# A new order of ScalarE's and VectorE's work within an attention item

## The chip, the cores and the metric

The kernel runs on one core of a Trainium2 chip. The metric is the device time of one execution in microseconds; the median of the runs counts. The engines are TensorE (PE in the profile), VectorE (DVE), ScalarE (ACT), GpSimd (POOL) and SyncE (SP). Each has its own program, and they wait for one another by semaphores alone.

## What is computed

`x` has 2 sequences of 1024 tokens of width 256, in float32. A cross attention to 77 context rows, a feed-forward block with ternary weights and a second cross attention come first. Then there are six layers of local attention and a gated feed-forward; the change lies in their attention:

```python
def attn_layer(x, Wqkv, qs, ksc, Wo):            # x: shift_tokens(x), width 256
    q, k, v = jnp.split(x @ Wqkv, 3, -1)         # 16 heads of 64 each
    q = l2norm(q) * qs
    k = l2norm(k) * ksc
    q = q * cos * scale + rotate_half(q) * sin * scale
    k = k * cos * inv + rotate_half(k) * sin * inv
    out = local_attention(q, k, v)               # windows of 64: own window and the one before
    return out @ Wo
for i in range(6):
    x = attn_layer(shift_tokens(x), ...) + x
    x = ffn_layer(shift_tokens(x), ...) + x
```

The norm of `l2norm` is a sum of squares over each head's 64 values; `local_attention` is a masked softmax over 128 keys for each query.

## The kernel before

The stream of tokens stays in SBUF. An attention item is one tile of 128 tokens of one sequence, so a layer has 16 items, which alternate between the two sequences. All four engines run the same list of items, each with a hand-written order inside `step(previous, item, following, second)`, and the order of instructions in a `step` is the order in which that engine issues them. In the step of `item`, its scores, softmax and values are made, beside the projections, norms and rotation of `following`, the turned rows of `second` and the output projection of `previous`. In a layer's last step there is no `following`; work of the feed-forward block comes in its place. 15 of the 16 steps of a layer have a `following`, and only those get another order of instructions.

PSUM has three double banks. `pairs[0]` holds the query and then the key projection of `following`, and later its turned queries; `pairs[1]` and `pairs[2]` hold the scores of the two halves (8 heads each), then the turned probabilities, then the values.

TensorE's order in a step: query projection of `following` (`query_or_key(0)`), turning of the item's keys (`turn_k`, line 1905, `ident,rot`), first value projection, turned rows of `second`, scores of both halves (lines 1946, 1947), key projection (`query_or_key(1)`), turning of half 0's probabilities (line 1905, `ident,probs`), second value projection, values of half 0 (lines 1962, 1964), turning of half 1's probabilities, half of the previous item's output projection (lines 1911 to 1913), values of half 1, turning of the following item's queries (`turn_q`, line 1905, `ident,rot`), the rest of the output projection, turning of the output. `turn_k` waits for `normed[1]`, `turn_q` for `normed[0]` and for the keys' cosine product, which frees `pairs[0]`.

VectorE per step: `times_sin` (lines 1424, 1426) and `times_cos` (line 1435) of the following queries, `lower_scores` of half 0 (maximum, line 1461, and subtraction into `probs`, line 1464), `sum_squares` of the queries (reduction, line 1450, and floor, line 1453), `split_xT`, `lower_scores` of half 1, sine, sums and cosine of the following keys, then `values_out`, `add_output` and `split_oT`. `times_sin` and `sum_squares` wait for ScalarE's `squared`.

ScalarE per step: squares of the following queries (line 1670), copy of the keys, copy of values, copy of the turned rows, `exponentials` of half 0 (line 1719), `keep_past` (line 1714), `seed_norms(0)` (logarithm, line 1679, and exponential, line 1681), squares of the following keys, `copy_probsT` of half 0 (line 1724), exponential and copy of half 1, copy of values (line 1688), `seed_norms(1)`, copy of the queries (line 1702), leading part of the turned output. `seed_norms(i)` waits for the floored sums.

GpSimd turns seeds into inverse norms and finishes the rotation. Its order for each item:

```python
add_rotated(0, seq, this)
pool.wait_ge(seeded[0][seq], this)
refine_norms(0, seq, norms_before)
scale_by_norms(0, seq, this, norms)
pool.wait_ge(seeded[1][seq], this)
refine_norms(1, seq, norms_before)
...
    add_rotated(1, seq, this)
scale_by_norms(1, seq, this, norms)
```

`refine_norms` is four small instructions (lines 1297 to 1303) that wait for each other, `add_rotated` is line 1308, `scale_by_norms` line 1315.

Of the kernel before, what the change touches and what calls it, by code (L numbers as in the profile page):

```python
# [934 lines left out]
def local_layers(nc, stream, ident, early, attn_w, ffn_w, rope_tables, depth, kept, out):  # L935
# [12 lines left out]
    with counters, ctx:  # L948
# [458 lines left out]
        def _(dve):  # L1407
# [9 lines left out]
            def times_sin(i, item, last, pair=pairs[0]):  # L1417

                product = pair[:, :, :].rearrange("p b (h d) -> p (b h) d", d=HD)
                sin = layer_tables[:, 2 * i + 1, bass.ds(item.t, 1), :]  # L1420
                dve.wait_ge(squared[i][item.seq], item.this)
                if last:
                    dve.wait_ge(rotated[i][last.seq], last.this)
                dve.tensor_tensor(sin_part[i][:, :, 0:ROT], product[:, :, ROT:HD],  # L1424
                                  sin[:, :, 0:ROT].to_broadcast([P, HEADS, ROT]), ALU.mult)
                dve.tensor_tensor(sin_part[i][:, :, ROT:HD], product[:, :, 0:ROT],
                                  sin[:, :, ROT:HD].to_broadcast([P, HEADS, ROT]), ALU.mult)

            def times_cos(i, item, last, pair=pairs[0]):

                product = pair[:, :, :].rearrange("p b (h d) -> p (b h) d", d=HD)
                cos = layer_tables[:, 2 * i, bass.ds(item.t, 1), :]
                if last:
                    dve.wait_ge((qT_ready, kT_ready)[i][last.seq], last.this)
                dve.tensor_tensor(rot[i][:], product, cos.to_broadcast([P, HEADS, HD]), ALU.mult)\  # L1435
                    .then_inc(cos_done[i][item.seq], 1)
# [6 lines left out]
            def sum_squares(i, item, squares=sq):  # L1443


                seq, cols = item.seq, slice(i * HEADS, (i + 1) * HEADS)
                s = sums[seq][:, cols]
                dve.wait_ge(squared[i][seq], item.this)
                dve.wait_ge(norm_step[i][seq], item.before * NORM_OPS)
                dve.tensor_reduce(s, squares, AXIS_X, ALU.add).then_inc(summed[i][seq], 1)  # L1450
                dve.wait_ge(summed[i][seq], item.this)
                dve.wait_ge(normed[i][seq], item.before)
                dve.tensor_tensor(s, s, smallest[:], ALU.max).then_inc(floored_sums[i][seq], 1)

            def lower_scores(item, half, last):

                seq = item.seq
                cols = slice(half * HALF, (half + 1) * HALF)
                scores = pairs[1 + half][:, :, :].rearrange("p b (i k) -> p (b i) k", k=P)
                dve.wait_ge(scores_ready[half][seq], item.this)  # L1460
                dve.tensor_reduce(top[:, cols], scores, AXIS_X, ALU.max).then_inc(top_ready[half][seq], 1)  # L1461
                dve.wait_ge(top_ready[half][seq], item.this)
                dve.wait_ge(probsT_ready[half][1 - seq], last)
                dve.tensor_tensor(probs[:, half], scores, top[:, cols].rearrange("p (h o) -> p h o", o=1)  # L1464
                                  .to_broadcast([P, HALF, P]), ALU.subtract).then_inc(lowered[half][seq], 1)
# [53 lines left out]
            def run_layer(layer, final):  # L1519
# [32 lines left out]
                def step(previous, item, following, second):  # L1552
                    last = item.before if item.seq == 0 else item.this
                    if not following:
                        statistics(layer_tiles, layer_tiles + 1)
                        normalise(layer_tiles, layer_tiles + 1)
                    if following:
                        times_sin(0, following, item)
                        times_cos(0, following, item)
                    lower_scores(item, 0, last)  # L1560
                    if following:
                        sum_squares(0, following)
                    if second:
                        split_xT(second)
                    if not following:
                        split_xnT(layer_tiles + 1, first_xnT)
                    lower_scores(item, 1, last)
                    if following:
                        times_sin(1, following, item)
                        sum_squares(1, following)  # L1570
                        times_cos(1, following, item)
                    if not following:
                        second_tile = (layer_tiles + 1)
                        statistics(second_tile, (layer_tiles + 2))
                        normalise(second_tile, (layer_tiles + 2))
                    values_out(item, last)
                    if previous:
                        add_output(previous)
                    split_oT(item)

                def split_xnT(this, source):
                    dve.wait_ge(xnT_copied, this)

                    dve.tensor_tensor(x_lo[:], source, x_hi[:].bitcast(F32), ALU.subtract).then_inc(xnT_split, 1)  # L1584
# [64 lines left out]
        def _(act):  # L1649
# [62 lines left out]
            def keep_past(item):  # L1712
                act.wait_ge(scores_ready[1][item.seq], item.this)
                act.activation(kT[item.seq][:, :, P:P + WINDOW], kT[item.seq][:, :, WINDOW:P], ACT.Copy)\
                    .then_inc(past_kept[item.seq], 1)
# [5 lines left out]
            def copy_probsT(item, half, last):  # L1721
                act.wait_ge(probsT_ready[half][item.seq], item.this)
                act.wait_ge(o_ready[half][1 - item.seq], last)
                act.activation(probsT[half].rearrange("p i n -> p (i n)"),  # L1724
                               pairs[1 + half][:, :, :].rearrange("p b n -> p (b n)"), ACT.Copy)\
                    .then_inc(probsT_copied[half][item.seq], 1)
# [27 lines left out]
            def run_layer(layer, final):  # L1754
# [22 lines left out]
                def step(previous, item, following, second):  # L1777
                    seq, this = item.seq, item.this
                    last = item.before if seq == 0 else this
                    if not following:  # L1780
                        split_pieces = (layer * 3 + 3)
                    if previous and following:
                        square(0, following, item)
                    copy_kT(item)
                    if not following:

                        act.wait_ge(ffn_w_loaded, (layer + 1) * DMA)
                        act.activation(w1_hi_cols[:, :], fw[:, 0:W1_COLS], ACT.Copy).then_inc(w1_hi_done, 1)
                        scaled_xnT(first_xn_bank, layer_tiles, layer_tiles + 1, first_xnT)
                        leading_xnT(layer_tiles, layer_tiles + 1, first_xnT)  # L1790
                    if following:
                        copy_values(0, following)
                    if second:
                        copy_xT(second)
                    exponentials(item, 0)
                    if following:
                        keep_past(item)
                    if following:
                        seed_norms(0, following)
                        square(1, following, item)  # L1800
                    copy_probsT(item, 0, last)
                    exponentials(item, 1)
                    copy_probsT(item, 1, last)
                    if not following:
                        keep_past(item)
                        act.wait_ge(w1_lo_done, split_pieces)
                        act.activation(w2_hi_cols[:, :], w2_cols, ACT.Copy).then_inc(w2_hi_done, 1)
                    if following:
                        copy_values(1, following)
                        seed_norms(1, following)  # L1810
                        copy_qT(following, item)
                    act.wait_ge(oT_ready[seq], this)
                    if previous:
                        act.wait_ge(y_ready[previous.seq], previous.this)
                    act.activation(oT_hi[:].rearrange("p c n -> p (c n)"),
                                   pairs[1][:, :, :].rearrange("p b n -> p (b n)"), ACT.Copy)\
                        .then_inc(oT_copied[seq], 1)
                    if following:
                        mix_values(following)
# [518 lines left out]
```

## Time and profile before

| what | value |
|---|---|
| median of 3 runs | 3170.23 us (3169.7 to 3172.63) |
| the profiled execution | 3171.47 us, span 3169.7 us |
| busy share of the span | PE 94%, VectorE 70%, ScalarE 54%, GpSimd 41% |
| one layer's attention (440 to 760.5 us) | PE 311.5 us busy of 320.5, VectorE 236.1, ScalarE 174.4, GpSimd 159.3 |
| instructions | 76747 |

The span is the profiled execution's time between its first and last instruction; about 1.8 us lie around it. The busy shares are means over stages of different kinds. In a timeline row the first number is the start, the second the duration; a bracket at the end says how long the engine idled before and what ended that.

### The profile page before, as it was taken

To read this page: it belongs to the slowest core of one execution; us is meant where nothing else is said; L and a number is where in the kernel's file an instruction comes from. 1 tells how busy PE (TensorE), PEld (TensorE's weight loads), DVE (VectorE), ACT (ScalarE), POOL (GpSimd) and SP (SyncE) were. 2 spreads that over 40 slices of the span, in tenths; PEclk is the share of its full clock that TensorE was granted. 3 is DMA by queue.
4 is the path that set the end of the run, shared out by engine and by line. 5 is a ranking of instruction groups with operands and counts; after the bars stand their busy time and mean duration, and the time that the engine had idled before them with its cause. 6 is when DMAs were issued, how large, how long until landed. Compare 5 with 4: busy or idle time off the path is not lost.

```text
span 3169.7 us, 76747 instructions
## 1 busy us (share of the span) xinstructions
PE 2992.1 (94%) x31034; PEld 2616.3 (83%) x31034; DVE 2204.6 (70%) x3496; ACT 1726.9 (54%) x2719; POOL 1309.4 (41%) x1665
## 2 busy tenths in 40 slices
PE   7867969999999999999999999999999999999999
PEld 6646858888988888988888988879888889888889
DVE  6685757776577776677775677775677765777765
ACT  4565545555555555555555555555555555555554
POOL 1022344544344544254443344453345443445440
PEclk9998989999999999999999999999999999999999
DMA  3100010001110002110002200012100011100011
GB/s 136 41 1 6 17 52 21 20 19 53 56 49 20 19 22 61 46 50 20 19 20 75 61 21 20 19 41 61 55 21 19 20 53 55 49 20 19 22 35 51
DMA packets 84410, 115.80 MB, mean 37 GB/s; under 512 B 12876, under 2 KB 70746, under 8 KB 80730
## 3 DMA queue, kind: packets, MB, share of 16 engines
q1 hardware_dynamic: 71130, 67.98, 7.1%
q10 hardware_dynamic: 12928, 42.91, 5.3%
q8 instruction: 247, 4.05, 0.5%
q14 instruction: 105, 0.86, 0.1%
HBM read 55.93 MB, written 4.19 MB: 19 GB/s over the span
## 4 chain that ended last, share of the span: by engine, by line
PE 56%; DVE 16%; issue 6%; ACT 4%; POOL 3%; SPq 1%; DMA 1%; DVEq 0%; ACTq 0%; POOLq 0%
PE pair L1905 11%; DVE top L1461 7%; PE pair L2010 4%; PE pair L2012 4%; PE pair L2011 4%; DVE probs L1464 3%; DVE sums L1450 3%; PE pair L1962 3%; ACT probs L1719 3%; PE pair L1889 3%; PE pair L1891 3%; PE pair L1890 3%; PE pair L1946 3%; PE small L1911 3%; PE small L1913 3%
## 5 line engine op out<-in xcount | busy, mean ns | idle before, releaser
L1308 POOL TENSOR_TENSOR rot<-rot,sin_part 128x1024 f32<-128x1024 f32 x186 | 443.3, 2383 | 445.1 <-DVE rot L1435 445.1
L1719 ACT ACTIVATE probs<-probs 128x1024 f32<-128x1024 f32 x192 | 203.3, 1059 | 320.2 <-DVE probs L1464 320.2
L1315 POOL TENSOR_TENSOR rot<-rot,inverse 128x1024 f32<-128x1024 f32 x192 | 365.9, 1906 | 21.3 <-POOL rot L1308 0.4
L2010 PE MATMUL pair<-x_hi,w_hi 128*114 128x256 f32 (+1 forms) x1152 | 330.4, 287 | 4.7 <-DVE x_lo L1584 4.7
L2012 PE MATMUL pair<-x_hi,w_lo 128*114 128x256 f32 (+1 forms) x1152 | 324.9, 282 | 0.0
L2011 PE MATMUL pair<-x_lo,w_hi 128*114 128x256 f32 (+1 forms) x1152 | 323.9, 281 | 0.0
L1889 PE MATMUL pair<-wqkv_hi,x_hi 128*128 128x512 f32 x720 | 300.2, 417 | 2.4 <-DVE x_lo L1491 2.4
L1891 PE MATMUL pair<-wqkv_hi,x_lo 128*128 128x512 f32 x720 | 283.5, 394 | 0.0
L1890 PE MATMUL pair<-wqkv_lo,x_hi 128*128 128x512 f32 x720 | 281.6, 391 | 0.0
L1670 ACT ACTIVATE work<-pair 128x1024 f32<-128x1024 f32 x186 | 189.3, 1018 | 166.2 <-PE pair L1891 165.9
L1461 DVE TENSOR_REDUCE top<-pair 128x8 f32<-128x1024 f32 x192 | 234.1, 1219 | 54.6 <-PE pair L1947 54.6
L1724 ACT ACTIVATE probsT<-pair 128x1024 f32<-128x1024 f32 x192 | 196.6, 1024 | 123.5 <-PE pair L1905 123.5
L1297 POOL TENSOR_TENSOR newton<-inverse 128x16 f32<-128x16 f32 x192 | 47.5, 247 | 516.6 <-ACT inverse L1681 516.6
L1962 PEld LDWEIGHTS pair<-V,probsT 128*64 128x64 f32 x3072 | 193.7, 138 | 73.5 <-issue 52.9
L1962 PE MATMUL pair<-V,probsT 128*64 128x65 f32 x3072 | 217.9, 224 | 23.4 <-ACT probsT L1724 23.4
L1464 DVE TENSOR_TENSOR probs<-pair,top 128x1024 f32<-128x1024 f32 x192 | 235.1, 1224 | 6.6
L1435 DVE TENSOR_TENSOR rot<-pair,layer_tables 128x1024 f32<-128x1024 f32 x192 | 233.4, 1216 | 0.0
L1911 PE MATMUL small<-wo_hi,oT_hi 128*128 128x256 f32 x768 | 229.7, 299 | 0.0
L1424 DVE TENSOR_TENSOR sin_part<-pair,layer_tables 128x512 f32<-128x512 f32 x192 | 131.7, 686 | 139.7 <-ACT work L1670 139.7
L1850 ACT ACTIVATE work<-pair,fw 114x256 f32<-114x256 f32 (+1 forms) x288 | 133.0, 470 | 173.1 <-PE pair L2012 173.1
L1905 PE MATMUL pair<-ident,probs 128*128 128x128 f32 x1536 | 204.5, 276 | 23.7 <-ACT probs L1719 14.3
L1450 DVE TENSOR_REDUCE sums<-work 128x16 f32<-128x1024 f32 x186 | 224.8, 1208 | 0.0
(264 smaller groups left out, 9079.6 us busy)
## 6 DMA issues: line engine op xcount, KB each, us to landing
V<-V ACTq DMA_DIRECT2D x96, 260.0 KB, 2.9
probs<-in_attn_w SPq DMA_DIRECT2D x30, 512.0 KB, 3.5
fw<-in_ffn_w ACTq DMA_DIRECT2D x6, 2140.0 KB, 9.2
xs<-stream SPq DMA_DIRECT2D x192, 64.0 KB
xs<-stream SPq DMA_DIRECT2D x192, 63.5 KB
attn_rest<-in_attn_w SPq DMA_DIRECT2D x6, 1152.0 KB, 5.3
layer_tables<-in_rope SPq DMA_DIRECT2D x6, 1024.0 KB, 5.8
bit_raw<-in_bit_w SPq DMA_DIRECT2D x3, 1024.0 KB, 6.9
```

The source lines that it names most:

```text
L1308: pool.tensor_tensor(rot[i][:], rot[i][:], sin_part[i][:], ALU.add).then_inc(rotated[i][seq], 1)
L1315: pool.tensor_tensor(rot[i][:], rot[i][:], inv.to_broadcast([P, HEADS, HD]), ALU.mult)\
L1461: dve.tensor_reduce(top[:, cols], scores, AXIS_X, ALU.max).then_inc(top_ready[half][seq], 1)
L1464: dve.tensor_tensor(probs[:, half], scores, top[:, cols].rearrange("p (h o) -> p h o", o=1) .to_broadcast([P, HALF, P]), ALU.subtract).the ...
L1889: mm(out, hi[:, c, :], w_hi[:, c, :], start=(c == 0), stop=False)
L1890: mm(out, hi[:, c, :], w_lo[:, c, :], start=False, stop=False)
L1891: final = mm(out, lo[:, c, :], w_hi[:, c, :], start=False, stop=(c == KC - 1))
L1905: final = tr(pairs[g][:, c // 4, (c % 4) * P:(c % 4 + 1) * P], rows[:, c * P:(c + 1) * P], ident[:])
L1962: mm(out[0:WINDOW, :], probsT[half][:, at, 0:WINDOW], V[seq][1 - b][:, head, :], start=True, stop=True)
L2010: mm(out, w1_hi[:, c, at:at + n], x_hi[:, c, :, :], start=(c == 0), stop=False)
L2011: mm(out, w1_hi[:, c, at:at + n], x_lo[:, c, :, :], start=False, stop=False)
L2012: last = mm(out, w1_lo[:, c, at:at + n], x_hi[:, c, :, :], start=False, stop=(c == KC - 1))
```

## The change

On VectorE the lowering of half 1 comes right after that of half 0, ahead of the sums of the queries' squares and the residual of the turned rows; and the keys' cosine product comes ahead of the sums of the keys' squares. On ScalarE the copy of half 0's turned probabilities and the exponential of half 1 come ahead of seed 0 and of the key squares. Nothing is added or left out, and TensorE, GpSimd and SyncE keep their orders. In a step without `following` the order comes out as it was.

```diff
                     lower_scores(item, 0, last)
+                    if not following:
+                        split_xnT(layer_tiles + 1, first_xnT)
+                    lower_scores(item, 1, last)
                     if following:
                         sum_squares(0, following)
                     if second:
                         split_xT(second)
-                    if not following:
-                        split_xnT(layer_tiles + 1, first_xnT)
-                    lower_scores(item, 1, last)
                     if following:
                         times_sin(1, following, item)
+                        times_cos(1, following, item)
                         sum_squares(1, following)
-                        times_cos(1, following, item)
...
                     exponentials(item, 0)
                     if following:
                         keep_past(item)
+                    copy_probsT(item, 0, last)
+                    exponentials(item, 1)
                     if following:
                         seed_norms(0, following)
                         square(1, following, item)
-                    copy_probsT(item, 0, last)
-                    exponentials(item, 1)
                     copy_probsT(item, 1, last)
```

## Rows read from the trace of the kernel before

**Rows 1.** The page's first part: busy us (share of the span) and instructions of each engine.

```profile
PE 2992.1 (94%) x31034; PEld 2616.3 (83%) x31034; DVE 2204.6 (70%) x3496; ACT 1726.9 (54%) x2719; POOL 1309.4 (41%) x1665
```

**Rows 2.** Busy us by engine (instructions), granted clock and DMA, layer 0's attention.

```profile
440.00:760.50 320.50, 311.52 (x3550) 266.51 (x3548) 236.14 (x314) 174.42 (x257) 159.33 (x186) 1.00 0.11 27
```

**Rows 3.** Timeline of PE: start us, us, engine, line, operation, tiles, idle before.

```profile
445.24 1.07 PE L1905 MATMUL pair<-ident,rot 128*128 128x128 f32 x8 [0.99 <-POOL rot L1315]
...
697.95 1.04 PE L1905 MATMUL pair<-ident,rot 128*128 128x128 f32 x8
...
705.69 1.03 PE L1905 MATMUL pair<-ident,probs 128*128 128x128 f32 x8
...
708.31 0.24 PE L1962 MATMUL pair<-V,probsT 128*64 128x65 f32 x1 [0.21 <-ACT probsT L1724]
...
709.58 1.09 PE L1905 MATMUL pair<-ident,probs 128*128 128x128 f32 x8
...
711.97 0.27 PE L1962 MATMUL pair<-V,probsT 128*64 128x65 f32 x1
...
713.05 1.09 PE L1905 MATMUL pair<-ident,rot 128*128 128x128 f32 x8
...
719.03 1.03 PE L1905 MATMUL pair<-ident,rot 128*128 128x128 f32 x8
...
760.60 1.06 PE L1905 MATMUL pair<-ident,rot 128*128 128x128 f32 x8 [1.84 <-POOL rot L1315]
```

**Rows 4.** Timeline of ACT over the same item.

```profile
698.15 1.02 ACT L1670 ACTIVATE work<-pair 128x1024 f32<-128x1024 f32 x1 [1.75 <-PE pair L1891]
...
704.41 1.06 ACT L1719 ACTIVATE probs<-probs 128x1024 f32<-128x1024 f32 x1 [3.14 <-DVE probs L1464]
...
705.37 0.61 ACT L1714 ACTIVATE kT<-kT 128x512 f32<-128x512 f32 x1
...
705.89 0.20 ACT L1679 ACTIVATE inverse<-sums 128x16 f32<-128x16 f32 x1
...
706.25 1.01 ACT L1670 ACTIVATE work<-pair 128x1024 f32<-128x1024 f32 x1
...
710.71 1.03 ACT L1724 ACTIVATE probsT<-pair 128x1024 f32<-128x1024 f32 x1 [1.18 <-PE pair L1905]
...
711.63 0.59 ACT L1688 ACTIVATE V<-small 128x512 f32<-128x512 f32 x1
...
712.11 0.22 ACT L1679 ACTIVATE inverse<-sums 128x16 f32<-128x16 f32 x1
...
712.36 0.22 ACT L1681 ACTIVATE inverse<-inverse 128x16 f32<-128x16 f32 x1
```

**Rows 5.** Timeline of DVE over the same item.

```profile
699.21 0.69 DVE L1424 TENSOR_TENSOR sin_part<-pair,layer_tables 128x512 f32<-128x512 f32 x1 [1.55 <-ACT work L1670]
...
707.21 1.22 DVE L1464 TENSOR_TENSOR probs<-pair,top 128x1024 f32<-128x1024 f32 x1
...
708.35 0.68 DVE L1424 TENSOR_TENSOR sin_part<-pair,layer_tables 128x512 f32<-128x512 f32 x1
...
709.55 1.21 DVE L1450 TENSOR_REDUCE sums<-work 128x16 f32<-128x1024 f32 x1
...
710.79 0.18 DVE L1453 TENSOR_TENSOR sums<-sums,smallest 128x16 f32<-128x16 f32 x1
...
710.88 1.22 DVE L1435 TENSOR_TENSOR rot<-pair,layer_tables 128x1024 f32<-128x1024 f32 x1
```

**Rows 6.** Timeline of POOL over the same item.

```profile
706.42 0.22 POOL L1297 TENSOR_TENSOR newton<-inverse 128x16 f32<-128x16 f32 x1 [2.34 <-ACT inverse L1681]
...
707.62 1.91 POOL L1315 TENSOR_TENSOR rot<-rot,inverse 128x1024 f32<-128x1024 f32 x1
...
712.65 0.22 POOL L1297 TENSOR_TENSOR newton<-inverse 128x16 f32<-128x16 f32 x1 [3.12 <-ACT inverse L1681]
...
716.26 1.91 POOL L1315 TENSOR_TENSOR rot<-rot,inverse 128x1024 f32<-128x1024 f32 x1
```

## The prediction

> **What bounds the kernel now.** I read the page's first part, then one layer's attention as a window, then the timelines of the four engines over one item in the middle of layer 1 (0-based), and last the first and the last turning of the keys in layer 0. The page says that TensorE is busy for 94% of the span [rows 1], and the window that it is busy for 311.5 of 320.5 us of a layer's attention at full granted clock [rows 2]. That looks like an engine at its limit, but the reader should look for the loop behind it. TensorE turns the keys of one item at 697.95 and those of the next at 719.03, an interval of 21.08 us [rows 3]. The second turning needs the next item's normalised keys, which GpSimd finishes at 716.26 + 1.91 = 718.17 [rows 6]. Where TensorE does wait for GpSimd (at 445.24 and 760.60) it starts 0.14 us after that end, so here the keys are 719.03 - 718.17 - 0.14 = 0.72 us early. The loop "keys turned, scores, softmax and squares, seeds, GpSimd, keys turned" thus takes 20.36 us and TensorE's own order 21.08. A thing that lengthens the loop by under 0.72 costs nothing; everything above is paid once an interval.
>
> There are 15 such intervals a layer. From the first to the last turning of layer 0 it is 760.60 - 445.24 = 315.36 us [rows 3], also where the first interval is shorter. The other five layers read 315.5 to 315.8 in the same view (96 turnings of keys in all); the six sum to 1893.3 us.
>
> **What the change removes on TensorE.** The first values product waits 0.21 us for the copy of half 0's turned probabilities (708.31), which stands behind two seeds and the key squares. The turning of half 1's probabilities comes 1.27 us after the first values product, where the same pair of steps at 711.97 and 713.05 takes 1.08 [rows 3]: 0.19 us of waiting for half 1's exponential. The copy can now follow the shift of the kept keys: it starts when the first turning is done, 705.69 + 1.13 = 706.82 (1.13 is turning to copy at 709.58 and 710.71 [rows 3, 4]), and the values product could start some 0.3 us earlier. Both waits together are worth 0.5 us an interval at most, if nothing else comes in.
>
> **What it puts in their place.** I carry the same item through the new order, with start-to-start distances of before. TensorE's path from keys turned to probabilities turned is unchanged, 697.95 to 705.69.
> - ScalarE: copy of half 0 at 706.82; 0.92 later (710.71 to 711.63) the exponential of half 1, 707.74. VectorE has lowered half 1 by then: both lowerings now follow each other, so the second ends one reduction with its floor (709.55 to 710.88, 1.33) and a short residual earlier than 707.21 + 1.22 = 708.43, near 706.8 [rows 5]. The exponential is followed after 0.96 (704.41 to 705.37) by the two steps of seed 0, 708.70, and after 0.36 (705.89 to 706.25) by the key squares, 709.06 instead of 706.25 [rows 4]. Seed 0's own sums are there by about 708.1.
> - VectorE: squares to sine products takes 1.06 (698.15 to 699.21 [rows 4, 5]), so the keys' sine products start at 710.12 instead of 708.35. The engine has nothing to put into that gap, as it has lowered, summed and split already. The pair of sine products takes 1.20 (708.35 to 709.55), then comes the cosine product at 711.32, then, 1.14 later (707.21 to 708.35, an instruction of the same length), the keys' reduction at 712.46 instead of 709.55, the floor 1.24 later at 713.70, done at 713.88 [rows 5].
> - ScalarE: seed 1 was held by its own queue at 712.11, 1.14 after its sums were done (710.79 + 0.18 = 710.97). Now it waits for them: 713.93 with 0.05 for the hand-over. Its second step is 0.25 later, 714.18, GpSimd's first step 0.29 after that (712.36 to 712.65), 714.47 instead of 712.65 [rows 4 to 6]: 1.82 us late.
> - GpSimd: nothing is moved there, but the wait for seed 1 stands ahead of the addition of the keys' sine part and of their scaling. These three go as one: 712.65 to 718.17, 5.52 us [rows 6]. They now end at 719.99 (714.47 + 5.52), and the keys can be turned at 720.13.
>
> The delay is made up of 1.77 for the late squares (710.12 for 708.35) and 1.14 for the cosine product put before the reduction, less the 1.09 that seed 1 used to lie idle. The new interval is 720.13 - 697.95 = 22.18; I take 22.17 by the sum of the steps. It is closed: in the next item everything from the turning of the keys on is shifted alike, and what doesn't hang on it (query projection, its squares, sine and cosine) is early.
>
> **Side paths.** The queries' turning needs the keys' cosine product done, 711.32 + 1.22 = 712.54, and the scaled queries: seed 0 second step 708.93, GpSimd 709.23, four small steps 1.20 and 1.91 to 712.34 (706.42, 707.62 [rows 6]). TensorE would come there at about 712.5 instead of 713.05, so this wait is near nothing. The reciprocals now stand behind the floor, 713.80 instead of about 713.2; the turning of the output may wait 0.5 us. All this lies in TensorE's order, which has 22.17 - 20.6 = 1.6 us to spare by then. The DMA issue of the mixed values and SP's loads keep their places and cover. The first item of a layer has no previous one, but the same distance, 445.24 to the next keys done, so it counts like the others. The last item and the feed-forward stages execute the order of before.
>
> **The sum.** 90 intervals of 22.17 are 1995.3 us; less 1893.3 this is 102.0 us more. The profiled execution took 3171.5 us (its span 3169.7), so 3273.5, and 1.2 less, 3272, against the median of 3170.2. The unseen parts are the hand-over of 0.05 (0 to 0.15) and whether each start-to-start distance holds with another neighbour; I allow -0.2 to +0.2 an interval, 18 us either way, 3254 to 3290.
>
> **A rule and the trace.** Of 320.5 us in a layer's attention, VectorE is busy for 236 and GpSimd for 159 [rows 2]; neither is near full, and still they would set the interval. The Trainium skill (Perfetto Trace Analysis, Identifying the Most-Contended Engine) says to take the engine with the highest occupancy as the bound and work on that one first, and its next section to find the gaps on it and make what they wait for start sooner. By that rule the two waits removed are what counts, and the sum would be rival 1's.
>
> **Rivals.**
> 1. Faster: the two waits go and the loop stays hidden. The gain is 0.5 x 90 = 45 us, 3125 us. For it speaks that both waits are in the rows; against it, that the loop of 20.36 may then grow by only 0.24 before it is longer than the 20.6 that TensorE would need. It decides where seed 1 is late by less than 0.75 us (beyond that the kernel is no faster than before); I find 1.82. The rule above supports it. Chance 0.05.
> 2. Little or nothing: the delay reaches only about 0.7 us, because the squares aren't held up (for example if the exponential of half 1 found its place before the copy was ready). Then 3170, at most +6. In-order issue on ScalarE speaks against it. Chance 0.03.
> 3. Half the loss: VectorE's reduction or the seed comes earlier than I sum, 1.2 us late in place of 1.82, interval 21.55: (1939.5 - 1893.3) = +46, 3216. Chance 0.07.
> 4. More: the idle time before the keys lowers TensorE's clock. At a mean granted clock of 0.95 in attention the unchanged path of 7.74 us becomes 8.15, the interval 22.6, +139 us, 3309. The clock stays 1.00 over a whole layer in which TensorE idles for 9 us in all and waits of 1 to 1.8 us occur [rows 2, 3]; intervals with one wait of 1 us more are not far from that. Chance 0.07. The Trainium skill (TensorE: Matmul & The Clock Gate, Part 1) has the clock halved when the engine has gone idle, and its section on transposes has them not counted as busy as products are; by that rule a wait followed by eight transposes would be the place for it.
>
> The forecast itself has 0.78. The range is 3240 to 3295, the allowance above and a little of rival 3's side. A measurement here tells a change from none at about 0.2%. Faster 0.05, same 0.03, slower 0.92.
>
> **What the changed profile would show.** Key turnings 22.17 us apart, with a wait of about 1 us for GpSimd's scaling before nearly each one, where the trace of before has it at a layer's ends [rows 3]; GpSimd's first step after seed 1 16.5 us after the turning of the keys instead of 14.7; the two waits at the values product and the second turning gone or small; VectorE idle about 1.7 us ahead of the keys' sine products, released by the squares; a ScalarE wait for the floor ahead of seed 1; granted clock still 1.00. I am wrong if the intervals stay at 21.1 or below, or if the wait before the keys is found but is for something else than GpSimd.

## The result, and the profile after

The changed kernel takes 3271.24 us (median; 3270.09 to 3273.14) against 3171.43 us of the kernel before on the same chip: a ratio of 1.0316, 95% interval 1.0303 to 1.0329, some 100 us more. The profiled execution is 3270.09 us with a span of 3268.3. I had said 3272.

The page's first part hardly tells: every engine does the same work, and each share falls by one to three points because the span is longer. It answers to [rows 1].

```profile
PE 3027.1 (93%) x31026; PEld 2621.3 (80%) x31034; DVE 2188.7 (67%) x3496; ACT 1735.9 (53%) x2719; POOL 1307.2 (40%) x1665
```

The window over layer 0's attention answers to [rows 2]. It is 337 us long instead of 320.5 (from the first turning of the keys to the last it is 331.61 us instead of 315.36), PE idles for 21 us of it instead of 9, and the granted clock (third number from the end) is still 1.00.

```profile
440.00:777.00 337.00, 316.05 (x3556) 266.05 (x3555) 235.91 (x319) 175.69 (x257) 159.11 (x190) 1.00 0.11 28
```

The timeline of PE over one item in the middle of the layer answers to [rows 3] (start us, us, engine, line, operation, tiles; idle before and its releaser).

```profile
709.38 1.09 PE L1905 MATMUL pair<-ident,rot 128*128 128x128 f32 x8 [0.73 <-POOL rot L1315]
...
717.20 1.04 PE L1905 MATMUL pair<-ident,probs 128*128 128x128 f32 x8
...
720.63 1.09 PE L1905 MATMUL pair<-ident,probs 128*128 128x128 f32 x8
...
724.15 1.09 PE L1905 MATMUL pair<-ident,rot 128*128 128x128 f32 x8
...
726.86 1.09 PE L1905 MATMUL pair<-ident,attn_rest 128*128 128x128 f32 x8 [0.19 <-DVE attn_rest L1482]
...
731.45 1.09 PE L1905 MATMUL pair<-ident,rot 128*128 128x128 f32 x8 [0.74 <-POOL rot L1315]
```

Two things stand here together. The distance between the two turnings of probabilities has fallen from 3.89 us to 3.43: the intended gain is there, 0.46 us. And the keys' turning waits 0.73 us for GpSimd where it never waited inside a layer before; the next keys come 22.07 us after the last ones, not 21.08.

The bracket shows less than the whole delay, because it counts from the modelled end of the product before it. From start to start, the distances between the turnings shown are 7.82, 3.43, 3.52, 2.71 and 4.59 us. Before they were 7.74, 3.89, 3.47, 2.35 and 3.63 [rows 3], with the output's turning of before at

```profile
715.40 1.03 PE L1905 MATMUL pair<-ident,attn_rest 128*128 128x128 f32 x8
```

So 0.46 us is gained between the turnings of probabilities, 0.36 is lost ahead of the output's turning and 0.96 ahead of the keys', and the small rest is 0.13.

The same stretch on ScalarE, VectorE and GpSimd, one fence for each (they answer to [rows 4], [rows 5] and [rows 6]):

```profile
718.27 1.03 ACT L1724 ACTIVATE probsT<-pair 128x1024 f32<-128x1024 f32 x1 [0.78 <-PE pair L1905]
719.19 1.05 ACT L1719 ACTIVATE probs<-probs 128x1024 f32<-128x1024 f32 x1
720.14 0.21 ACT L1679 ACTIVATE inverse<-sums 128x16 f32<-128x16 f32 x1
...
720.50 1.01 ACT L1670 ACTIVATE work<-pair 128x1024 f32<-128x1024 f32 x1
...
725.33 0.22 ACT L1679 ACTIVATE inverse<-sums 128x16 f32<-128x16 f32 x1 [2.06 <-DVE sums L1453]
725.58 0.22 ACT L1681 ACTIVATE inverse<-inverse 128x16 f32<-128x16 f32 x1
```

```profile
721.54 0.69 DVE L1424 TENSOR_TENSOR sin_part<-pair,layer_tables 128x512 f32<-128x512 f32 x1 [1.60 <-ACT work L1670]
...
722.74 1.22 DVE L1435 TENSOR_TENSOR rot<-pair,layer_tables 128x1024 f32<-128x1024 f32 x1
723.88 1.21 DVE L1450 TENSOR_REDUCE sums<-work 128x16 f32<-128x1024 f32 x1
725.12 0.18 DVE L1453 TENSOR_TENSOR sums<-sums,smallest 128x16 f32<-128x16 f32 x1
```

```profile
725.87 0.22 POOL L1297 TENSOR_TENSOR newton<-inverse 128x16 f32<-128x16 f32 x1 [2.10 <-ACT inverse L1681]
...
729.49 1.91 POOL L1315 TENSOR_TENSOR rot<-rot,inverse 128x1024 f32<-128x1024 f32 x1
```

Counted from the turning of the keys, the key squares start at 11.12 us (before: 8.30), the floor of the keys' sums at 15.74 (12.84), GpSimd's first step after seed 1 at 16.49 (14.70), and the keys are scaled at 22.02 (20.22). The bracket at seed 1 is the step to look at: the seed used to be held by its own queue when its sums were long done, and now it waits 2.06 us for them.

### The profile page after: what moved, and what is told of

It reads as the page before. It is cut to its first block, busy times and chain, and to the rows that moved or that the text cites. A ratio compares the mean times of both kernels' runs of the same rounds, so it can differ in the third digit from the quotient of the medians.

```text
span 3268.3 us, 76739 instructions
## 1 busy us (share of the span) xinstructions
PE 3027.1 (93%) x31026; PEld 2621.3 (80%) x31034; DVE 2188.7 (67%) x3496; ACT 1735.9 (53%) x2719; POOL 1307.2 (40%) x1665
## 4 chain that ended last, share of the span: by engine, by line
PE 44%; POOL 16%; DVE 10%; ACT 9%; issue 7%; SPq 1%; DMA 1%; DVEq 0%; ACTq 0%; POOLq 0%
POOL rot L1308 7%; PE pair L1905 6%; POOL rot L1315 6%; PE pair L1946 5%; PE pair L2010 4%; PE pair L2012 4%; PE pair L2011 4%; PE pair L1889 3%; DVE rot L1435 3%; DVE sums L1450 3%; ACT probs L1719 3%; ACT work L1670 3%; PE pair L1890 3%; PE pair L1891 3%; DVE sin_part L1426 2%
## 5 line engine op out<-in xcount | busy, mean ns | idle before, releaser
L1905 PE MATMUL pair<-ident,rot 128*128 128x128 f32 x1536 | 212.5, 282 | 87.4 <-POOL rot L1315 87.3
L1905 PEld LDWEIGHTS pair<-ident,rot 128*128 128x128 f32 x1536 | 167.8, 142 | 133.3 <-POOL rot L1315 94.1
L1496 DVE TENSOR_TENSOR oT_lo<-pair,oT_hi 128x1024 fp32r<-128x1024 f32 x96 | 117.6, 1225 | 187.1 <-ACT oT_hi L1815 187.1
```

Source lines behind the costliest of these rows:

```text
L1905: final = tr(pairs[g][:, c // 4, (c % 4) * P:(c % 4 + 1) * P], rows[:, c * P:(c + 1) * P], ident[:])
```

## The experiments

The interval below is the distance between the ends of two scalings of keys (line 1315, every second of 192 such rows), its mean over the 90 intervals. It is 21.04 us before and 22.10 after. Each ratio is to runs of the kernel before on the same chip; these medians lie between 3170.8 and 3171.8 us.

| kernel | median us | ratio to before (95%) | interval us |
|---|---|---|---|
| the change | 3271.2 | 1.0316 (1.0303 to 1.0329) | 22.10 |
| the swap of cosine and sums alone | 3172.1 | 1.0001 (0.9992 to 1.0011) | 21.04 |
| ScalarE's half alone | 3318.7 | 1.0459 (1.0442 to 1.0476) | 22.64 |
| VectorE's half alone | 3424.9 | 1.0799 (1.0783 to 1.0815) | 23.84 |
| the change without the swap | 3242.8 | 1.0225 (1.0208 to 1.0242) | 21.83 |
| the change, early addition | 3283.8 | 1.0356 (1.0342 to 1.0370) | 22.29 |
| the same, no floor of the keys' sums | 3169.5 | 0.9996 (0.9986 to 1.0005) | 20.99 |
| the same, floor with one input | 3285.6 | 1.0360 (1.0344 to 1.0375) | 22.28 |
| before, early addition | 3165.1 | 0.9980 (0.9971 to 0.9989) | 20.97 |
| before, residual later | 3157.8 | 0.9956 (0.9943 to 0.9968) | 20.86 |
| the same, kept keys later | 3147.4 | 0.9922 (0.9908 to 0.9935) | 20.75 |
| the same, early addition | 3139.0 | 0.9896 (0.9881 to 0.9911) | 20.66 |

The theory under test is the loop: the keys' late seed makes GpSimd late and TensorE waits. The rivals were that one half or one edit carries the loss, and that the new order costs TensorE time for itself.

**The swap alone.** The kernel before, with

```diff
                         times_sin(1, following, item)
+                        times_cos(1, following, item)
                         sum_squares(1, following)
-                        times_cos(1, following, item)
```

> The kernel before with one of the edits alone: the keys' cosine product ahead of the keys' sums on VectorE. Loop theory: the sums end 1.14 us later, at 712.10 in the item read, and seed 1 starts at 712.11 anyway, so it is at most 0.05 us late, inside the slack of 0.72: interval 21.1, time 3171 (within 0.2%). Rival, the swap itself makes the loss (its 1.14 us goes straight to seed 1): interval 21.5 and about 3209.

3172.1 us, no difference. The floor starts 1.1 us later in the item (13.97 us after the turning of the keys, not 12.84), and the seed behind it still stands in its old place in ScalarE's queue. An edit that adds 1.14 us to the loop's sum in the changed kernel is free in the kernel before, since the seed idled for as long.

**ScalarE's half alone.** In `step` of the kernel before:

```diff
+                    copy_probsT(item, 0, last)
+                    exponentials(item, 1)
                     if following:
                         seed_norms(0, following)
                         square(1, following, item)
-                    copy_probsT(item, 0, last)
-                    exponentials(item, 1)
```

> ScalarE's half of the change alone, VectorE as before. Loop theory: half 1's exponential waits for VectorE's old place of the lowering (708.47), seed 0 and the key squares follow at 709.8, sine 710.85, sums 712.05, cosine done 714.6; the queries' turning waits for that cosine product, 1.6 us later than before, and TensorE's own order passes it on: interval 22.7, 3320 us, more than the whole change. Rival, the loss belongs to VectorE's half: 3171.

3318.7 us, interval 22.64, as the loop theory has it. The timeline of PE shows the place it named, the turning of the queries:

```profile
713.54 1.09 PE L1905 MATMUL pair<-ident,rot 128*128 128x128 f32 x8 [1.47 <-DVE rot L1435]
```

**VectorE's half alone.** The VectorE part of the diff, ScalarE as before.

> VectorE's half of the change alone, ScalarE as before. Loop theory: seed 0 stands ahead of the copy of half 0 and waits for sums that now come 2.4 us later; the copy of half 0 moves from 707.15 to 709.4, the exponential of half 1 to 710.3, and TensorE's values and second turning with them: interval 22.95, 3340 us. Rival, the loss belongs to ScalarE's half: 3171.

Right in kind, wrong in size: 3424.9 us, 85 above what I said, interval 23.84 for 22.95. The copy of half 0 is late as expected, and PE waits 2.44 us for it:

```profile
718.54 0.34 PE L1962 MATMUL pair<-V,probsT 128*64 128x65 f32 x1 [2.44 <-ACT probsT L1724]
```

But then the clock falls. The windows before, around and after this wait (busy us by engine, then the granted clock, third from the end):

```profile
710.00:715.00 5.00, 5.00 (x58) 4.21 (x47) 4.93 (x5) 1.58 (x2) 2.06 (x1) 1.00 0.06 17
715.00:720.00 5.00, 2.56 (x32) 2.05 (x32) 3.86 (x7) 3.20 (x5) 2.79 (x5) 0.83 0.02 5
720.00:725.00 5.00, 5.00 (x67) 4.68 (x64) 1.49 (x4) 1.83 (x4) 0.66 (x3) 0.83 0.00 0
```

The values products behind the wait come 0.11 us apart where they come 0.06 apart in the kernel before. The distances between the turnings of the keys alternate between 24.6 and 23.2 us. Two in a row as windows:

```profile
705.93:730.54 24.61, 22.17 (x240) 19.29 (x239) 15.78 (x21) 11.49 (x17) 10.29 (x12) 0.93 0.08 18
730.54:753.69 23.15, 20.69 (x240) 17.88 (x239) 15.78 (x21) 11.48 (x17) 10.28 (x12) 1.00 0.08 19
```

PE idles for 2.4 to 2.5 us in both, and only the granted clock differs, 0.93 and 1.00. So 23.2 is near the sum that I had made, and some 1.4 us in every second interval is what the lower clock costs. So rival 4 of the prediction exists in this kernel, after a wait of 2.4 us in each item; with waits of 0.73 us, in the change, the clock stays at 1.00 in the middle of a layer. The two halves alone cost 147 and 253 us, together 100: each half makes the other's instruction wait, and the pair doesn't.

**The change without the swap.** The changed kernel, sums of the key squares ahead of the cosine product again.

> The changed kernel with the keys' sums back ahead of the cosine product. Loop theory: seed 1 is then on time for GpSimd (0.7 us late), but the cosine product ends 1.33 us later, at 713.9, and the queries' turning, output projection, output turning and query projection stand behind it on TensorE: interval 22.0, 3256 us, little better than 3271. The waits before the keys' turning vanish and stand before the queries' turning. Rival, the swap made the loss: 3171.

3242.8 us, interval 21.83 (22.0 expected). The wait has moved to the queries' turning, as said:

```profile
721.66 1.09 PE L1905 MATMUL pair<-ident,rot 128*128 128x128 f32 x8 [1.13 <-DVE rot L1435]
```

So without the swap TensorE waits for the cosine product, with it for GpSimd, and the swap makes 28 us of the 100. The other 71 us stand with the late key squares, which both kernels have in common and ScalarE's half has too; no run moves the key squares alone.

**GpSimd's addition ahead of its wait.** In the changed kernel:

```diff
                         scale_by_norms(0, seq, this, norms)
+                        if seq or adds_first_keys:
+                            add_rotated(1, seq, this)
                         pool.wait_ge(seeded[1][seq], this)
                         refine_norms(1, seq, norms_before)
-                        if seq or adds_first_keys:
-                            add_rotated(1, seq, this)
```

> The changed kernel, and GpSimd adds the keys' sine part (2.38 us) before it waits for seed 1 instead of behind it. Loop theory: that takes about 1.9 us off the keys' loop, which ends at about 20.2; what is left is a second loop, keys' floor, then the reciprocals and the output's scaling, output turning, query projection, keys' turning, of 21.1 to 21.2. Interval 21.15, 3172 to 3185 us. Rival, the changed order costs TensorE time for itself, with GpSimd only the last to be waited for: 3271. Rival, the intended gain is free once GpSimd is out of the way: 3125 to 3135.

Neither: 3283.8 us, 12 more than the changed kernel and 100 off what I expected. The addition runs early, and something new stands on VectorE. First VectorE's timeline, then GpSimd's, then PE's:

```profile
726.18 1.21 DVE L1450 TENSOR_REDUCE sums<-work 128x16 f32<-128x1024 f32 x1
727.43 1.33 DVE L1453 TENSOR_TENSOR sums<-sums,smallest 128x16 f32<-128x16 f32 x1
```

```profile
726.35 2.38 POOL L1308 TENSOR_TENSOR rot<-rot,sin_part 128x1024 f32<-128x1024 f32 x1 [0.26 <-DVE rot L1435]
```

```profile
730.32 1.09 PE L1905 MATMUL pair<-ident,attn_rest 128*128 128x128 f32 x8 [1.34 <-DVE attn_rest L1482]
```

The floor, a maximum of 16 values with a constant tile, takes 1.33 us instead of 0.18, and ends at 728.76, 0.03 us after GpSimd's addition (728.73). The reduction before it, with one SBUF input, isn't longer while the addition runs. All 90 floors of this run that start inside an addition take 1.30 to 1.35 us and end 0.03 to 0.04 us behind it; the other 102 take 0.17 to 0.18. No semaphore makes the one wait for the other, so the engines hold each other up in a second way besides the semaphores named at the start. Everything behind the floor (reciprocals, output scaling, turning of the output) is 1.15 us late, and this was the very loop that I expected to be next. Two more runs of the changed kernel with the early addition test it.

With the floor of the keys' sums left out (16 values in each item; seed 1 waits for `summed`):

```diff
-                dve.tensor_tensor(s, s, smallest[:], ALU.max).then_inc(floored_sums[i][seq], 1)
+                if i == 0:
+                    dve.tensor_tensor(s, s, smallest[:], ALU.max).then_inc(floored_sums[i][seq], 1)
```

> The changed kernel with GpSimd's early addition (3284 us), and the floor of the keys' sums (16 values, the maximum with 1e-24) left out; seed 1 waits for the sums themselves. In the run with the early addition that floor took 1.33 us in place of 0.18, from inside GpSimd's addition to 0.03 us behind its end. Theory of a collision: VectorE's instruction with two SBUF inputs can't run while GpSimd's addition does; without the floor about 1.3 us go out of the loop that sets the interval, which falls from 22.3 to 21.0: 3170 to 3180 us. Rival, the loop theory missed another wait of about 1.1 us on TensorE's own order, and the long floor only fills idle time: 3265 to 3284.

3169.5 us, interval 20.99: 114 us go with an instruction that takes 0.18 us when nothing is in its way. This run also bears out the loop theory for the change: with GpSimd's part shortened and the collision gone, the new order costs nothing. It gains nothing either. The two turnings of probabilities are 3.43 us apart as in the change, but the output's turning comes 2.66 us after the queries' instead of 2.35, with a wait for VectorE, whose reciprocals now stand behind the sums of the keys:

```profile
714.62 1.09 PE L1906 MATMUL pair<-ident,attn_rest 128*128 128x128 f32 x8 [0.15 <-DVE attn_rest L1483]
```

So freeing GpSimd uncovers a second wait, on VectorE's side. With the floor as tensor_scalar:

```diff
-                dve.tensor_tensor(s, s, smallest[:], ALU.max).then_inc(floored_sums[i][seq], 1)
+                dve.tensor_scalar(s, s, 1e-24, None, ALU.max).then_inc(floored_sums[i][seq], 1)
```

> As the run with the early addition, with the floors written as tensor_scalar (one SBUF input and an immediate) in place of tensor_tensor with two SBUF inputs. Theory of a collision in its narrow form, two SBUF inputs alone are what collides: the keys' floor falls back to about 0.2 us and the time to 3175 to 3190. In its wide form (the Trainium skill, GPSIMD Engine Reference, has instructions of a 2-port mode contend as well): the floor still takes about 1.3 us and the time stays 3284.

3285.6 us, no difference to the two-input form: the wide form holds. In VectorE's timeline and then GpSimd's:

```profile
730.00 1.33 DVE L1453 TENSOR_SCALAR sums<-sums 128x16 f32<-128x16 f32 x1
```

```profile
728.92 2.37 POOL L1308 TENSOR_TENSOR rot<-rot,sin_part 128x1024 f32<-128x1024 f32 x1 [0.27 <-DVE rot L1435]
```

**The same addition in the kernel before**, as control.

> The control: the same move on GpSimd in the kernel before. Loop theory: the keys are ready about 0.6 us earlier, which TensorE doesn't need inside a layer; only a layer's last turning, which waits 1.84 us now, gains 0.6: 6 x 0.6 is 4 us, 3167 us (0.1%). Rival, GpSimd's order is worth time by itself: 3120 or less.

3165.1 us, 6.7 us less (4 expected). Inside a layer TensorE's turnings keep their 21.1 us; the gain is at the layers' ends, where the wait before the last turning of the keys is 0.90 us instead of 1.84 [rows 3]:

```profile
757.76 1.06 PE L1905 MATMUL pair<-ident,rot 128*128 128x128 f32 x8 [0.90 <-POOL rot L1315]
```

Six times 0.94 are 5.6 us; I had taken 0.6 for each.

**Two small moves in the kernel before.** First the residual of the turned rows behind the lowering of half 1:

```diff
                         sum_squares(0, following)
-                    if second:
-                        split_xT(second)
...
                     lower_scores(item, 1, last)
+                    if second:
+                        split_xT(second)
```

> The kernel before with one move on VectorE: the residual of the turned rows (0.33 us) goes behind the lowering of half 1. Loop theory: in before TensorE's own order sets the interval and the wait for half 1's exponential is real, so the second turning comes 0.19 us earlier and the interval falls to 20.9: 17 us less, 3154. Rival, TensorE's waits before the second turning are hidden by something else: 3171.

3157.8 us, interval 20.86: 14 us less, where I expected 17. Then also on ScalarE:

```diff
-                    if following:
-                        keep_past(item)
                     if following:
                         seed_norms(0, following)
                         square(1, following, item)
                     copy_probsT(item, 0, last)
                     exponentials(item, 1)
+                    if following:
+                        keep_past(item)
```

> As the run before it, and ScalarE shifts the kept keys (0.52 us) behind half 1's exponential instead of ahead of seed 0. Loop theory: seed 0, the key squares and the copy of half 0 come 0.1 to 0.5 us earlier and none of them later, so both waits of TensorE shrink and the keys' loop is shorter too: interval 20.8, 30 us less than before, 3141. Rival as before: 3171.

3147.4 us, interval 20.75: 24 us less, where I expected 30. In the trace of this kernel the two turnings of probabilities are 3.58 us apart (3.89 before, 3.43 in the change):

```profile
703.62 1.03 PE L1905 MATMUL pair<-ident,probs 128*128 128x128 f32 x8
...
707.20 1.09 PE L1905 MATMUL pair<-ident,probs 128*128 128x128 f32 x8
```

So two thirds of the change's gain are to be had without its loss. And with GpSimd's early addition, which here comes after the floor:

> The kernel before with the three moves that gained alone: the residual of the turned rows behind the lowering of half 1, the kept keys' shift behind half 1's exponential (3147 together), and GpSimd's early addition (3165 alone). The addition starts after the keys' cosine product, when the floor is done already, so nothing collides. Both gains add: 3147 less 6, 3141 us, 1.0% under before. Rival, the early addition gains nothing once TensorE's own order is shorter: 3147; collision theory against me: if the addition meets the floor, 3200 and more.

3139.0 us, a ratio of 0.9896 (0.9881 to 0.9911): 32 us under the kernel before, 132 under the changed one.

## Why the prediction was right, and where its steps were off

**The bound.** The loop through GpSimd with 0.72 us to spare was the right thing to look for. With the hand-over of 0.05 us that the change shows in the middle of a layer, the spare time was 0.81 us: the keys come 1.79 us late, and 1.79 - 0.81 is 0.98, where the item read grew by 0.99. The swap alone stays inside the spare time and costs nothing; the changed kernel exceeds it and pays in every interval.

**The removed waits.** 0.5 us at most was the estimate, 0.46 us is the fall in the distance of the two turnings. Rival 1 took this gain as the result; it is in the trace and is lost again before the keys.

**The new places, step by step.** By my sum, counted from the turning of the keys: key squares 11.11, floor 15.75, GpSimd 16.52, keys scaled 22.04. Measured: 11.12, 15.74, 16.49, 22.02. Inside these, two terms were off against each other: turning of keys to turning of probabilities takes 7.82 us, not 7.74, and the copy follows that turning after 1.07, not 1.13. The hand-over from GpSimd to TensorE was oversized: 0.05 us (731.40 to 731.45) where I took 0.14 from a layer's ends. So a middle interval is 22.04 instead of 22.17.

**The same for all 90.** This step failed in size. The last interval of a layer is 22.53 us in layer 1, not 22.1: in that step TensorE makes the masks as whole 128 x 512 products ahead of each half's scores, so that in layer 0 the turning of probabilities comes 8.34 us after the keys' and not 7.82; the kernel before hid most of that (21.21 for 21.12), and the loop now holds it. In layers 1 and 4 the second interval is 22.75, with a granted clock of 0.92 in the window from 936 to 945 us in layer 1. The mean is 22.10, so the intervals carry 1989.1 - 1893.2 = 96 us of the span's 98.6; I had 102. The other 2.8 us lie between the layers' attention, which I had costed at nothing: the five stretches from a layer's last keys to the next layer's first sum to 2.4 us more, the one after the last layer is 1.2 longer, the start 0.8 shorter. What stands there is the wait of a layer's last turning of keys, 3.54 us where it was 1.84 [rows 3], and a lower clock behind it. The windows of the changed kernel at the end of layer 0's attention:

```profile
766.00:776.00 10.00, 6.36 (x76) 5.72 (x73) 7.70 (x15) 4.00 (x7) 7.37 (x10) 1.00 0.22 50
776.00:781.00 5.00, 4.90 (x38) 4.04 (x42) 0.90 (x3) 3.39 (x2) 1.79 (x5) 0.66 0.47 189
```

In the 5 us behind the last turning of the keys the clock is 0.50 to 0.67 in all six layers, and 1.00 in all six in the kernel before, where the wait is 1.84. The stretches between the layers differ (from 0.1 less to 1.2 more), and the start has nothing to do with the change: over the kernels of this case the first turning of the keys comes anywhere from 443.1 to 446.8 us. That the clock is the cause of the 2.8 us is my reading, not shown by a run.

That 3272 lies within 1 us of the result is in part luck. The intervals came out 6.2 us below my sum and the stretches between the layers 2.8 above it, and the median lay 1.2 us above the profiled execution where I had taken 1.2 below.

**Side paths.** The output's turning waits 0.19 to 0.24 us by its brackets and comes 0.36 us later from start to start, not 0.5; the queries' turning shows no wait. The wait before the keys is 0.73 us by its bracket, I had said about 1.

**The rule and the trace.** The page's shares still name TensorE as the most contended engine, with 93% for its products and 80% for its weight loads. The rule of the Trainium skill (Perfetto Trace Analysis, Identifying the Most-Contended Engine) led to rival 1, whose gain is real and is not the result: an engine with 40% of the span sets the interval. What the rule leaves right is the next step on the same page, to follow the gaps on that engine to what they wait for; that is the way the bracket at 731.45 is read.

**The rivals.** Rival 2 and 3 needed a smaller delay; it was 1.79 us. Rival 4 came about in small, at the layers' ends and in two second intervals, for 3 to 4 us of the 100 (an estimate: twice 0.7 us in the two second intervals and at most the 2.8), and in full in the run with VectorE's half alone. What I had not seen at all is the collision of VectorE and GpSimd. It doesn't touch the change itself (all 192 floors take 0.17 to 0.18 us there), but it spoilt the first expectation of a mend.

## What the runs showed of the hardware

GpSimd's addition of 128 x 1024 values (2.38 us) and a VectorE instruction with two SBUF inputs, or a tensor_scalar from SBUF to SBUF, did not run together in any row read here: the later one ended only after the earlier one, with 16 values a partition and with 1024. The 90 floors that start inside the addition, in each of the two runs that keep them, take 1.30 to 1.35 us instead of 0.18. The Trainium skill (GPSIMD Engine Reference, Key points) says that the two share their SBUF interfaces and contend for VectorE instructions in a 2-port mode or with two SBUF inputs; the traces agree for two SBUF inputs. The tensor_scalar was held up as well (1.33 us); no row shows which mode it ran in. The reduction with one input (1.21 us, with the addition beside it) is untouched. The collision was to be read in the trace of before, at the start of layer 2, where VectorE itself adds two SBUF tiles. VectorE's row and then GpSimd's:

```profile
1351.50 1.98 DVE L1441 TENSOR_TENSOR rot<-rot,sin_part 128x1024 f32<-128x1024 f32 x1
```

```profile
1350.50 1.91 POOL L1315 TENSOR_TENSOR rot<-rot,inverse 128x1024 f32<-128x1024 f32 x1
1352.36 1.20 POOL L1297 TENSOR_TENSOR newton<-inverse 128x16 f32<-128x16 f32 x1
```

VectorE's addition ends 1.07 us after GpSimd's scaling, and GpSimd's next instruction on 16 values takes 1.20 us, to 0.08 us behind VectorE's end. A small instruction with an odd duration is a wait that no releaser names.

TensorE's clock: after waits of 2.44 us an item, the granted clock was 0.83 in the windows around them, a mix of its two levels of 1.2 and 2.4 GHz; with 0.73 us an item it stayed at 1.00 in all but two of the 84 intervals ahead of a layer's last, and in the 5 us behind a layer's last wait of 3.54 us it was 0.50 to 0.67. The length of one wait doesn't decide it alone: last waits of 1.84 us left it at 1.00 in all six layers of the kernel before, and in the run without the keys' floor, where they are 1.76, it fell in two of six. The Trainium skill (TensorE: Matmul & The Clock Gate, Part 1) has the clock fall to 1.2 GHz when the engine has idled; the traces agree for the longer waits. A fall cost 0.7 us of an interval in the change and some 1.4 us in the run with VectorE's half.

## What to carry to other kernels

Before an instruction is moved ahead of another, write down for both how long their results lie unused now: the sum of what is added to a loop matters only beyond that slack, and the slack is read from the engine that the loop passes through last, here one that is busy for 40% of the span. Two halves of a reordering can be worse alone than together, and the best part of it may be had by moving only what nobody waits for (here a residual and a copy, 24 us, with GpSimd's addition 32). When work on GpSimd is moved, look at which two-input VectorE instructions it will then run beside.
